# Second expert stage in pairs: shared rows joined by a matmul, so that two scatters go out together

**Profile.** The page is one execution under the profiler, slowest core; times in us unless marked ns, Lnnn a source line. Parts: engine busy times, 40 slices in busy tenths (PEclk is TensorE's granted clock), DMA queues, the critical chain, the costliest instruction groups (busy, mean ns, idle before and its releaser), DMA issues. The chain is left out here.

```text
span 2081.1 us, 33794 instructions
## 1 busy us (share of the span) xinstructions
PE 1787.1 (86%) x11330; PEld 1141.7 (55%) x11330; DVE 1253.2 (60%) x3079; ACT 1071.1 (51%) x2132; POOL 871.6 (42%) x938
## 2 busy tenths in 40 slices
PE   5999997999737899999999999996999999866773
PEld 3656655888622344445545444553556656755672
DVE  4878885443345677777777777761878877322221
ACT  4766763111024577777777777773667765100000
POOL 1101101688736566666666665500101100555553
PEclk9999998999967899999999999997999999999986
DMA  2443533999734333434444444312233431777763
GB/s 82 129 129 128 161 130 107 254 260 260 154 102 122 112 113 114 113 113 113 121 125 130 131 119 113 95 41 83 79 92 105 130 114 53 202 189 183 179 164 40
DMA packets 218233, 269.71 MB, mean 130 GB/s; under 512 B 18378, under 2 KB 185322, under 8 KB 218094
## 3 DMA queue, kind: packets, MB, share of 16 engines
q1 hardware_dynamic: 193518, 230.20, 36.6%
q0 software_dynamic: 24576, 37.77, 9.8%
HBM read 136.17 MB, written 80.25 MB: 104 GB/s over the span
## 5 line engine op out<-in xcount | busy, mean ns | idle before, releaser
L1259 DVE TENSOR_REDUCE a_smax<-a_p_ring 128x1 f32<-128x512 f32 (+2 forms) x768 | 353.8, 505 | 153.6 <-PE a_p_ring L1346 148.5
L1161 ACT ACTIVATE a_probs<-a_p_ring 128x512 f32<-128x512 f32 x640 | 363.8, 606 | 104.1 <-PE a_p_ring L1358 102.4
L1346 PE MATMUL a_p_ring<-p_ks,p_qs 100*128 100x512 bf16 (+3 forms) x1024 | 247.4, 306 | 45.9 <-ACT a_probs L1161 20.6
L611 ACT ACTIVATE e_silu<-e_p_up 88x256 f32<-88x256 f32 x128 | 48.6, 380 | 458.7 <-PE e_p_up L653 360.8
L653 PE MATMUL e_p_up<-e_xT,h_w 128*88 128x128 f32 x2048 | 259.1, 282 | 0.0
L47 POOL TENSOR_TENSOR f_rstd<-f_mv,eps 128x4 f32<-128x4 f32 x32 | 25.6, 799 | 554.2 <-DVE f_mv L41 549.6
L1358 PE MATMUL a_p_ring<-p_qs,p_ks 103*128 103x512 bf16 (+3 forms) x1024 | 244.2, 305 | 7.0 <-ACT a_probs L1161 6.7
L653 PEld LDWEIGHTS e_p_up<-e_xT,h_w 128*88 128x88 f32 x2048 | 243.3, 164 | 0.2
L455 PE MATMUL f_p_up<-f_xnT,f_ws1T 128*128 128x512 f32 x384 | 187.7, 612 | 1.5 <-ACT f_xnT L250 1.5
L575 POOL DMA_INDIRECT e_got<-rows,slot_token x128 | 126.5, 988 | 145.0 <-issue 135.3
L625 DVE TENSOR_TENSOR e_hidden<-e_silu,e_p_up 88x256 f32<-88x256 f32 x128 | 53.4, 417 | 221.5 <-ACT e_silu L611 165.3
(11 more groups left out here) (142 smaller groups left out, 3243.4 us busy)
## 6 DMA issues: line engine op xcount, KB each, us to landing
h_w<-w_in SPq DMA_DIRECT2D x128, 352.0 KB
p_qs<-a_parts SPq DMA_DIRECT2D x192, 128.0 KB, 2.5
p_ks<-a_parts SPq DMA_DIRECT2D x192, 128.0 KB, 2.5
h_w<-w_in SPq DMA_DIRECT2D x128, 176.0 KB
rows<-f_row SPq DMA_DIRECT2D x32, 640.0 KB, 6.9
h_x<-x_in SPq DMA_DIRECT2D x16, 512.0 KB, 5.9
acc<-h_x SPq DMA_DIRECT2D x16, 512.0 KB, 2.8
acc<-blank SPq DMA_DIRECT2D x16, 512.0 KB, 4.0
```

The costliest lines, as they stand in the source:

```text
L1161: nc.scalar.activation(to[:], p_score[s][:], ACT.Exp, scale=SCALE).then_inc(score_free[s], 1)
L1259: ins = nc.vector.tensor_reduce(smax[:, t, 4 * g + h:4 * g + h + 1], p_score[s][:, at:at + length], AX.X, ALU.max)
L1346: ins = nc.tensor.matmul(p_score[s][:, at:at + length], qs[1 - u][0:SR + MASK, 4 * g + h, t * P:(t + 1) * P], ks[1 - u][0:SR + MASK, 4 * g ...
```

**Starting point.**

| | value |
|---|---|
| time, median of 3 runs | 2084.57 us (2081.97 to 2087.45) |
| the profiled execution | 2082.85 us, span 2081.1 us |
| first expert stage, 375 to 425 us | PE 46.74 us busy, POOL 35.99 us, DMA share 1.00, 277 GB/s |
| first expert stage, 475 to 525 us | PE 45.31 us busy, POOL 39.86 us, DMA share 0.97, 255 GB/s |
| second expert stage, 1800 to 1900 us | PE 70.51 us busy, POOL 56.67 us, DMA share 0.79, 194 GB/s |
| second expert stage, 1900 to 2000 us | PE 72.67 us busy, POOL 54.33 us, DMA share 0.73, 179 GB/s, PE clock 0.91 |

**Reference program.**

```python
x = x + 0.5 * ffn(layernorm(x))     # first expert stage
x = x + attention(layernorm(x))
x = x + 0.5 * ffn(layernorm(x))     # second expert stage

def ffn(x):                          # E = 64 experts, K = 6, CAP = 128
    scores = softmax(xf @ gate_w.T)
    _, idx = top_k(scores + gate_b, K)
    ...
    xb = zeros((E, CAP, D)).at[se, pos].set(xf[tok], mode='drop')
    h = silu(einsum('ecd,eid->eci', xb, w1)) * einsum('ecd,eid->eci', xb, w3)
    yb = einsum('eci,edi->ecd', h, w2)
    ...
    y = zeros_like(xf).at[tok].add(contrib * wf[:, None])
    z = silu(xf @ ws1.T) * (xf @ ws3.T) @ ws2.T
    return y + z
```

**Patch.** In the second stage the experts go in pairs. Before the stage a search compares every slot of an even expert with all slots of the odd one after it: TensorE spreads the odd expert's tokens over all partitions, and VectorE writes the matrix of equalities `same` and reduces it. A slot of the even expert whose token the odd one also holds is directed to a second block of dummy rows (`slot_to`), and a matmul with `same` adds its result to the odd expert's row. GpSimd then issues both additions of a pair without a wait between them, and waits for the pair before. Both gathers of a pair follow its additions. The loops of TensorE and VectorE in this stage are written out, and `out` has 128 more dummy rows.

```diff
+        in_pairs = len(accs) == 1
...
                 def add(e, s):
+                    to_rows = slot_to[:, e // 2:e // 2 + 1] if in_pairs and e % 2 == 0 else w.slot_token[:, e:e + 1]
                     nc.gpsimd.indirect_dma_start(
                         out=accs[e % len(accs)], out_offset=bass.IndirectOffsetOnAxis(
-                            ap=w.slot_token[:, e:e + 1].bitcast(U32), axis=0),
+                            ap=to_rows.bitcast(U32), axis=0),
                         in_=y[s][:], in_offset=None, compute_op=ALU.add).then_inc(added[e % len(accs)], 16)
...
-                for e in range(E):
+                if in_pairs:
+                    pool.wait_ge(redirected, 1)
+                for e in range(0, E if in_pairs else 0, 2):
+                    pool.wait_ge(y_scaled, e + 2)
+                    wait_count(pool, added[0], 16 * e)
+                    add(e, e % LANES)
+                    add(e + 1, (e + 1) % LANES)
+                    if e:
+                        pool.sem_inc(y_free, 2)
+                    for n in range(e + LANES, min(e + LANES + 2, E)):
+                        gather(n, n % LANES)
+                for e in range(0 if in_pairs else E):
                     pool.wait_ge(y_scaled, e + 1)
...
-                    nc.vector.tensor_scalar(y[s][:], p_y[s % 2][:], got[s][:, bass.ds(e + D, 1)], 0.5,
-                                            ALU.mult, ALU.mult).then_inc(y_scaled, 1)
+                    ins = nc.vector.tensor_scalar(y[s][:], p_y[s % 2][:], got[s][:, bass.ds(e + D, 1)], 0.5,
+                                                  ALU.mult, ALU.mult)
+                    if in_pairs and s % 2:
+                        dve.drain()
+                        ins = nc.vector.tensor_tensor(y[s][:], y[s][:], p_join[:], ALU.add)
+                    ins.then_inc(y_scaled, 1)
+
+                def find_pairs():
+
+                    nc.vector.tensor_copy(token[:], w.slot_token[:]).then_inc(tokens_ready, 1)
+                    dve.drain()
+                    for n in range(E // LANES):
+                        some = slice(4 * n, 4 * n + 4)
+                        dve.wait_ge(tokens_spread, n + 1)
+                        nc.vector.tensor_tensor(
+                            same[:, some, :], p_up[n % 2][:],
+                            token[:, LANES * n:LANES * n + LANES:2].unsqueeze(2).to_broadcast([P, 4, P]),
+                            ALU.is_equal).then_inc(spread_read, 1)
+                        dve.drain()
+                        nc.vector.tensor_reduce(shared_with[:, some], same[:, some, :], AX.X, ALU.add)
+                    nc.vector.tensor_scalar(aside[:], token[:, 0:E:2], -1.0, w.dummy_row[:, 0:1], ALU.mult, ALU.add)
+                    dve.drain()
+                    nc.vector.tensor_tensor(aside[:], aside[:], shared_with[:], ALU.mult)
+                    dve.drain()
+                    nc.vector.tensor_tensor(slot_to[:], aside[:], token[:, 0:E:2], ALU.add).then_inc(redirected, 1)
...
-                pipeline(dve, bring, multiply, scale)
+                if in_pairs:
+                    find_pairs()
+                    pipeline_written(bring, multiply, scale)
+                else:
+                    pipeline(dve, bring, multiply, scale)
...
+                    if in_pairs and s % 2:
+                        pe.wait_ge(y_scaled, e)
+                        ins = nc.tensor.matmul(p_join[:], same[:, e // 2, :], y[s - 1][:], start=True, stop=True)
                     ins.then_inc(y_ready, 1)
 
-                pipeline(pe, turn, up, down)
+                if in_pairs:
+                    pe.wait_ge(tokens_ready, 1)
+                    for n in range(E // LANES):
+                        wait_count(pe, spread_read, n - 1)
+                        for k in range(4):
+                            odd = LANES * n + 2 * k + 1
+                            ins = nc.tensor.matmul(p_up[n % 2][:, k, :], token[:, odd:odd + 1].to_broadcast([P, P]),
+                                                   w.ident[:], start=True, stop=True)
+                        ins.then_inc(tokens_spread, 1)
+                    pe.wait_ge(spread_read, E // LANES)
+                    pipeline_written(turn, up, down)
+                else:
+                    pipeline(pe, turn, up, down)
+
+
+def pipeline_written(first, second, third):
+
+    def at(e):
+        return e, e // LANES, e % LANES
+
+    first(*at(0))
+    first(*at(1))
+    second(*at(0))
+    for e in range(E):
+        if e + 2 < E:
+            first(*at(e + 2))
+        if e + 1 < E:
+            second(*at(e + 1))
+        third(*at(e))
```

More of the change, by code:

```diff
@@ L544, in experts @@
         hidden = [sb(f"hidden{s}", [IH, 2, CAP]) for s in range(2)]
+        if in_pairs:
+            token = sb("token", [P, E])
+            same = sb("same", [P, E // 2, P])
+            shared_with = sb("shared_with", [P, E // 2])
+            aside = sb("aside", [P, E // 2])
+            slot_to = sb("slot_to", [P, E // 2], I32)
+            p_join = ps("p_join", [P, D])
+            tokens_ready, tokens_spread = sem("tokens_ready"), sem("tokens_spread")
+            spread_read, redirected = sem("spread_read"), sem("redirected")
         p_turn = [ps(f"p_turn{s}", [P, DC, CAP]) for s in range(2)]
@@ L1492, in _ @@
                 sp.dma_start(a[DUMMY:DUMMY + P, :], blank[:, 0:D]).then_inc(wrote, 16)
+            sp.dma_start(dram.out_rows[DUMMY + P:DUMMY + 2 * P, :], blank[:, 0:D]).then_inc(wrote, 16)
             sp.wait_ge(loaded, n)
-            sp.wait_ge(wrote, 16 * (1 + len(dram.accs)))
+            sp.wait_ge(wrote, 16 * (2 + len(dram.accs)))
         @block.vector
@@ L1605 @@
     dram.mask = put("mask_in", mask)
-    out = nc.dram_tensor("out", (TOK + P, D), F32, kind="ExternalOutput").ap()
+    out = nc.dram_tensor("out", (TOK + 2 * P, D), F32, kind="ExternalOutput").ap()
     dram.out_rows = out
```

**Estimate beforehand.** GpSimd's additions, each waiting for a landing, set the second stage's pace; pairing them saves 76 us and the search costs 12 us, so 64 us saved and 2021 us predicted, range 1998 to 2046 us.

**Outcome.** Change in run time: -2.5%.

The changed kernel takes 2035.38 us (median of 4 runs, 2029.93 to 2039.26) against 2086.01 us for the kernel before, measured beside it (4 runs). The ratio is 0.9753, 95% interval 0.9726 to 0.9780. The profiled execution took 2036.17 us with a span of 2034.4 us.

A forecast was written before the change was run, and what follows sets the result against it.

The forecast's parts named there:

- 76 us saved in the additions: Second expert stage: additions start over 216 us (31 x 6.9 + 1.9) instead of 292.1 us, 76 us fewer.
- 12 us for the search: Before the stage's first transpose: eight vector-engine rounds of comparison and reduction, moving the first addition by some 12 us.
- one landing wait for two experts: GpSimd's additions in the second stage: the change pays the landing once for two experts; before, additions started 4.64 us apart.
- 4.2 us for a landing: Second-stage additions: landings expected nearer 4.2 us, since the first stage held its DMA engines 0.97 to 1.00 busy.
- 6.9 us for a pair: Second stage: estimated time per pair of experts, above 6.36 us of GpSimd work and 6.4 us for the landing chain.
- 64 us forecast: Whole kernel: total saving, 76 us in the additions less 12 us for the search.
- the forecast's own sum: Pair's landing chain: first addition 1.89 us, second to its landing 3.74 us, then 0.75 us, giving 6.4 us.
- 3.74 us: Late in the second stage, before the change: time from an addition's start to its landing.
- The 0.75 us: Late in the second stage, before the change: time between an addition's landing and the next addition's start.
- The slower ending: Second addition queues, landing about 7 us after start: pair 9.7 us, time about 2106 us; slower by over 0.3%: 0.04.
- DMA share near 1.00: First stage, at 3.19 us per expert, held its DMA engines 0.97 to 1.00 busy; hence longer second-stage landings expected.
- TensorE as just below the pace: Second stage: tensor engine needs 2.8 to 3.2 us per expert plus some 0.2 us for half the joining matmul.

**Why the prediction was right, and where a term was short.**

The forecast was 2021 us, within 1998 to 2046, by 76 us saved in the additions less 12 us for the search. Measured were 2035.38 us, 0.9753 of the time before. The direction and the mechanism held, and the size came out 14 us smaller.

**The main cause, one landing wait for two experts: right.** In the second stage every addition to `out` waited for the one before to land. With the two additions of a pair free of shared rows, a pair waits once. GpSimd's waits for a landing fell from 62 (118.0 us) to 17 (37.0 us), and the stretch from the first addition to the start of the last from 292.1 to 231.2 us. With nothing but the wait between the two additions of a pair put back, the kernel took 2106.54 us, 71 us more than the changed kernel and 22 us more than the kernel before; in its trace 89.4 us of GpSimd's idle time stand before the second additions. Joining matmul, written-out loops and gathers in twos were all in that kernel, so none of them brings the gain by itself. The same landing wait carries the cost that stayed: with every second pair sent to another tensor, the time was 1998.17 us.

The Trainium skill, "DMA: Bandwidth & Descriptors", section "Anatomy of one DMA — SWDGE (gpsimd) path", puts most of a fixed 2 us of a DMA down to the receipt of its last write. The size here is near that: the last additions landed 3.7 to 3.9 us after their start, of which GpSimd was busy 1.6 us, and 2.1 to 2.3 us are left. The trace doesn't show what the rest is made of.

**The pace of a pair: the landing was taken too short.** The forecast put 4.2 us for a landing in the busy middle of the stage, as an estimate, and so 6.9 us for a pair; a pair took 7.40 us. The difference, 31 x 0.5 = 15.5 us, is most of the miss: the profiled span fell by 46.7 us, 17.3 us short of the 64 us forecast. By the forecast's own sum, 7.40 us leaves about 4.8 us for a landing (7.40 - 1.89 - 0.75, an estimate). The estimate of 4.2 us started from 3.74 us, read in the last microseconds of the kernel, where no loads or gathers run. It is also one value for what is spread: before the change, additions from 1800 to 2040 us landed 3.6 to 6.1 us after their start, with a median of 4.2. So the forecast hit the typical landing and left out the long ones. In the changed kernel half of the 28 pairs with gathers behind them waited for a landing (14 waits, 28.1 us), landings on its chain took up to 6.4 us, and a pair took from 6.44 us, GpSimd's own work, to 9.08 us. A result that came late after the first pair added only 1.9 us. Whether the change itself made the landings longer, as its higher DMA share (0.90 against 0.77 from 1840 to 1900 us) would suggest, is not shown by these traces.

The 0.75 us that the forecast put between a landing and the next addition were read at the end of the kernel too. In the middle of the stage of the kernel before they are 0.2 to 0.3 us: the addition that starts at 1883.84 us lands after 4.8 us, and the next one starts 5.03 us after it. In the changed kernel they are 0.8 us there. So the step between two additions before, 4.64 us, had a longer landing and a shorter rest than the forecast read into it.

**What stretches the landing: the weight loads in the same DMA engines.** Without the loads of the second stage after the first eight experts the kernel took 2007.29 us, 28 us less. While gathers were still issued, GpSimd's waits for a landing fell from 14 (28.1 us) to 1 (1.1 us), and a pair in the middle took 6.44 us, which is GpSimd's own two additions and two gathers. The slower ending that the forecast named, a second addition queuing behind the first until 7 us after its start, did not come: the landings on the chain stayed at 6.4 us or less, and without the loads the same two additions close together passed unseen. The Trainium skill, "DMA: Bandwidth & Descriptors", section "Queues, rings and completion order", says that each DMA engine takes turns between the queues that have work, a whole packet at a time. The runs with and without loads agree with that; they don't show the turns themselves.

**The engines near their limit: no ceiling here.** The forecast took a DMA share near 1.00 as a reason for longer landings, and TensorE as just below the pace. TensorE was indeed below it, at 51.02 of 60 us. With the landing wait moved off the path by a second tensor, all traffic kept, the kernel ran at a DMA share of 1.00 and 262 GB/s, with 6.45 us for a pair, although a landing still took up to 6.4 us. So the loads cost time only through the landing that GpSimd waits for.

**The search for shared rows: the sum was near, its parts were not.** The forecast put 12 us for eight rounds of comparison and reduction, all of it moved to the first addition. The first addition came 27.3 us after the first gather instead of 14.5 us, 12.8 us later. But the search delayed the first transpose by only 10.4 us (13.5 us after the first gather, 3.1 us before the change), because its first microseconds ran while the first gathered rows were still on their way. These 10.4 us hold a pause of 2.4 us ahead of the seventh comparison that the forecast did not have and whose source the profile doesn't name. The other 2.4 us lie between the first transpose and the first addition, and were missing from the forecast: GpSimd's wait now ends with the joined result of the second expert. With one round of the search left, the first transpose was back at 3.1 us and the first addition came after 17.3 us, still 2.8 us later than before the change. That 12 and 12.8 are so close is therefore in part luck. How much of the search reaches the end is less sure. The kernel with one round took 2027.93 us, 7.5 us less by medians, with intervals that overlap, and in its trace the pairs ran at 7.56 us against 7.40 us and gave back 4.9 us.

**What to carry to other kernels.**

When additions to one tensor must wait for one another, count the landings on the chain and make each carry more work: joining the shared rows on an idle part of TensorE halved the waits at the price of a short search and a later first addition. Read the landing where the loads run, not at the quiet end of the kernel, and look at its spread: where a chain waits for it, the long landings count in full. Once the waits are halved, a second target for the additions shows how much of the rest is still wait: here 37 us, before whatever it costs to merge the two tensors.

**What the runs showed of the hardware that was not expected.**

- Full DMA engines did not slow this chain by themselves. At a share of 1.00 and 262 GB/s a pair took 6.45 us, and at a share of 0.53 and 92 GB/s 6.44 us; in between, at 0.90 and with a landing on the chain, 7.40 us on average.
- An adding scatter that lands after 3.7 us when nothing else runs took 3.6 to 6.1 us beside weight loads and gathers in the kernel before, and up to 6.4 us in the changed one. Beside gathers alone it kept GpSimd waiting, by the profile, once in 28 pairs.
- With the wait put back inside the pair, TensorE's mean granted clock was 0.84 from 1840 to 1900 us, so part of that stretch ran at the lower of its two levels (1.2 GHz, 0.5), with TensorE busy for 45.82 us. In the same stretch of the kernel before it was 1.00 (2.4 GHz) with 41.35 us busy. The busy time alone doesn't order the two; what made the clock differ was not looked for, and what it cost was not measured.
